# A grouped attention kernel: the second pass of a group written out on VectorE, the last network a group later, loop bounds in registers

### Which function is being tuned?

```python
B, T, E = 2048, 200, 64; N = 12500     # the tables have 12500 rows, and ids beyond them mean the last row
user_emb = user_table[user_id]
q = tag_table[target_tag]
target_artist_emb = artist_table[target_artist]
keys = tag_table[hist_tags] + artist_table[hist_artists]
qx = jnp.broadcast_to(q[:, None, :], keys.shape)
att_in = jnp.concatenate([qx, keys, qx - keys, qx * keys], axis=-1)
h = prelu(jnp.einsum('bti,oi->bto', att_in, att_w0) + att_b0, att_a0)     # 256 -> 80
h = prelu(jnp.einsum('bti,oi->bto', h, att_w1) + att_b1, att_a1)          # 80 -> 40
score = (jnp.einsum('bti,oi->bto', h, att_w2) + att_b2)[..., 0]
score = jnp.where(jnp.arange(T)[None, :] < seq_lengths[:, None], score, -1e9)
att = jax.nn.softmax(score, axis=1)
hist_att = jnp.einsum('bt,bte->be', att, keys)
feat = jnp.concatenate([user_emb, q, target_artist_emb, hist_att], axis=1)
z = prelu(feat @ mlp_w0.T + mlp_b0, mlp_a0)                               # 256 -> 128
z = prelu(z @ mlp_w1.T + mlp_b1, mlp_a1)                                  # 128 -> 64
return jax.nn.sigmoid((z @ mlp_w2.T + mlp_b2)[:, 0])
```

### Which lines change?

- DVE: `setup` is split into `setup_ids` and `setup_slots`. The second pass of a group (`second`) is written out, with both halves and the first two `extract`s of the next group placed within it; the loop starts at the third pass, inside an `If`. A part of what every `extract` wrote (`slot_open`, `slot_pair`) is written once per group in `setup_slots` for up to 408 slots: three small operations leave each `extract`, and three wider ones come into the setup, while `either` and its reduction give way to one operation.
- Last network: all of group g-2's is computed in the first pass of group g (and the start of the second, on DVE). On TensorE and ScalarE its five matrix steps now stand between the first pass's own steps. It has its own PSUM bank `p_m`; the two `p_1` tiles share one.
- Registers: ScalarE and DVE carry the bounds of the passes and the slots from group to group (`move_on`) and load those of the next one in `look_ahead`. On ScalarE that stands after `queries(g + 1)`, ahead of the loop.

```diff
+        p_1s = ps("p_1s", [P, SLOTS * PAIRS])
+        p_1 = [p_1s[:, k * PAIRS:(k + 1) * PAIRS] for k in range(SLOTS)]
...
+                first, end, r = bounds(act, from_, until, slots)
                 lift_first(0, g, r, first)
                 if before:
                     relu0(1, first - 1)
                 step(0, first, g)
+                if older:
+                    mlp_features(g - 2)
                 if before:
                     relu1(1, first - 1)
                 lift_first(1, g, r, first)
                 relu0(0, first)
                 if older:
+                    mlp_x0(g - 2)
+                users(g + 1)
+                step(1, first, g, first - 1 if before else None)
+                if older:
+                    mlp_x1(g - 2)
+                relu1(0, first)
+                if older:
                     mlp_exp(g - 2)
-                step(1, first, g)
-                if before:
-                    exp(first - 1)
-                relu1(0, first)
-                users(g + 1)
-                if before:
-                    mlp_features(g - 1)
                 queries(g + 1)
-                if before:
-                    mlp_x0(g - 1)
+                look_ahead(g)
                 with act.Fori(first + 1, end) as i:
                     lift_next(0, g, r, first, i)
                     relu0(1, i - 1)
@@ -725,24 +755,30 @@
                     relu0(0, i)
                     step(1, i, g, i - 1)
                     relu1(0, i)
+                move_on()
 
...
             def group(g, first, end, before, older):
                 turn(0, first)
+                if older:
+                    mlp_features(g - 2)
                 if before:
                     layer1(1, first - 1)
                 layer0(0, first)
+                if older:
+                    mlp_layer0(g - 2)
                 if before:
                     layer2(1, first - 1)
+                users(g + 1)
+                turn(1, first)
                 if older:
-                    mlp_layer2(g - 2)
-                turn(1, first)
+                    mlp_layer1(g - 2)
                 layer1(0, first)
                 layer0(1, first)
                 if older:
+                    mlp_layer2(g - 2)
+                queries(g + 1)
+                layer2(0, first)
+                if older:
                     spread(g - 2)
-                layer2(0, first)
-                users(g + 1, g - 1 if older else None)
-                if before:
-                    mlp_features(g - 1, 3)
-                queries(g + 1, before)
-                if before:
-                    mlp_layer0(g - 1, 3)
-                    mlp_layer1(g - 1)
                 with pe.Fori(first + 1, end) as i:
                     step(0, i, (1, i - 1))
                     step(1, i, (0, i))
...
+
+            def setup_slots(g, into, r):
+
+
+
+
+                dve.wait_ge(s_planned, 1)
+                dve.wait_ge(s_pairs, g + 1)
+                dve.tensor_tensor(copies[:, :], row_meta[:, LEFT:LEFT + 1], n_pairs[:, :], ALU.add).then_inc(s_copies, 1)
+                dve.tensor_scalar(slot_pair[:, bass.ds(half(g, 0, 1), CODES // 2)], slot_ids[:, 0:CODES // 2],
+                                  n_pairs[:, 0:1], None, ALU.is_lt).then_inc(s_copies, 1)
+                opens = slot_open[:, bass.ds(column(g, 0, 1), CODES)]
+                dve.wait_ge(s_planned, 1)
+                dve.wait_ge(s_ceiling, g + 1)
+                dve.tensor_scalar(opens, slot_ids[:, :], row_meta[:, UNITS:UNITS + 1], ceiling[:, 0:1],
+                                  ALU.is_lt, ALU.mult).then_inc(s_copies, 1)
+                dve.tensor_copy(slot_open[:, bass.ds(column(g, 0, 0), PASS)], zeros[:, 0:PASS]).then_inc(s_copies, 1)
+                dve.wait_ge(s_planned, 1)
                 dve.wait_ge(s_joined, 4 * g + 4)
                 dve.tensor_tensor((codes_0, codes)[into][:, :], coded[:, :], some[:, :], ALU.mult).then_inc(s_codes, 1)
-                dve.wait_ge(s_not_last, g + 1)
-                dve.tensor_tensor(copies[:, :], row_meta[:, LENGTH:LENGTH + 1], not_last[:, :], ALU.subtract) \
-                    .then_inc(s_copies, 1)
-                dve.tensor_copy(slot_open[:, bass.ds(column(g, r, 0), PASS)], zeros[:, 0:PASS]).then_inc(s_copies, 1)
-                dve.wait_ge(s_copies, 2 * g + 2)
+                dve.wait_ge(s_copies, 4 * g + 4)
                 dve.wait_ge(s_planned, 1)
                 dve.tensor_copy(slot_times[:, bass.ds(cell(g, 0), 1)], copies[:, :])
                 dve.tensor_scalar(slot_open[:, bass.ds(column(g, r, 0), 1)], copies[:, :], 0.0,
-                                  ceiling[into][:, 0:1], ALU.is_gt, ALU.mult).then_inc(s_setup, 1)
+                                  ceiling[:, 0:1], ALU.is_gt, ALU.mult).then_inc(s_opened, 1)
+                evens_ = opens.rearrange("p (n s) -> p n s", s=2)[:, :, 0]
+                dve.wait_ge(s_planned, 1)
+                dve.wait_ge(s_opened, g + 1)
+                dve.scalar_tensor_tensor(evens_, slot_ids[:, 0:CODES // 2], n_pairs[:, 0:1], evens_,
+                                         ALU.is_ge, ALU.mult).then_inc(s_setup, 1)
 
             def extract(g, n, into):
 
                 left = (codes_0, codes)[into]
-                dve.reg_add(made, made, 1)
                 dve.wait_ge(s_planned, 1)
                 dve.wait_ge(s_setup, g + 1)
                 dve.wait_ge(s_slots_0, cuts_0)
                 dve.wait_ge(s_slots, cuts)
+                dve.wait_ge(s_cut, made)
                 dve.max(top[:, :], left[:, :]).then_inc(s_top, 1)
                 dve.reg_add((cuts_0, cuts)[into], (cuts_0, cuts)[into], 1)
+                dve.reg_add(made, made, 1)
+                dve.wait_ge(s_planned, 1)
                 dve.wait_ge(s_top, made)
                 dve.tensor_copy(top_int[:, :], top[:, :]).then_inc(s_whole, 1)
                 dve.match_replace(left[:, :], top[:, :], left[:, :], 0.0).then_inc(s_cut, 1)
-                opens = slot_open[:, bass.ds(column(g, 0, n + 1), PASS)]
-                evens_ = top[:, :].rearrange("p (n s) -> p n s", s=2)[:, :, 0]
-                dve.tensor_scalar(opens, top[:, :], 0.0, ceiling[into][:, 0:1], ALU.is_gt, ALU.mult).then_inc(s_shut, 1)
-                dve.tensor_scalar(slot_pair[:, bass.ds(half(g, 0, n + 1), PASS // 2)], evens_, float(ROW_SPAN), None,
-                                  ALU.is_ge)
                 dve.wait_ge(s_planned, 1)
                 dve.wait_ge(s_whole, made)
                 dve.tensor_scalar(slot_rows[:, bass.ds(column(g, 0, n + 1), PASS)], top_int[:, :], ROW_SPAN - 1, None,
-                                  ALU.bitwise_and)
-                dve.wait_ge(s_cut, made)
-                dve.wait_ge(s_shut, made)
-                opens = opens.rearrange("p (n s) -> p n s", s=2)[:, :, 0]
-                dve.scalar_tensor_tensor(opens, evens_, float(ROW_SPAN), opens, ALU.is_lt, ALU.mult) \
-                    .then_inc((s_slots_0, s_slots)[into], 1)
+                                  ALU.bitwise_and).then_inc((s_slots_0, s_slots)[into], 1)
...
-            def group(g, first, end, before, older):
-                r = first_slots(dve, g)
+            from_, until, next_until, slots, next_slots, ago, ago_slots = (
+                dve.alloc_register(name)
+                for name in ("from_", "until", "next_until", "slots", "next_slots", "ago", "ago_slots"))
+
+            def look_ahead(g):
+
+                dve.reg_mov(next_until, end_of(dve, g + 1))
+                dve.reg_mov(next_slots, first_slots(dve, g + 1))
+
+            def move_on():
+                dve.reg_sub(ago, until, from_)
+                dve.reg_add(ago, ago, -1)
+                dve.reg_mov(ago_slots, slots)
+                dve.reg_mov(from_, until)
+                dve.reg_mov(until, next_until)
+                dve.reg_mov(slots, next_slots)
+
+            def fresh(g, first, before):
+
+                if before:
+                    dve.wait_ge(s_carried, first + 1)
+                    dve.wait_ge(s_group, g)
+                dve.wait_ge(s_planned, 1)
+                dve.memset(score[:, PASS:PASS + 1], HUGE).then_inc(s_state, 1)
+                dve.tensor_copy(held[:, bass.ds((first % 2) * (PASS + 1) + PASS, 1), :]
+                                .rearrange("p a e -> p (a e)"), zeros[:, 0:W]).then_inc(s_state, 1)
+                dve.wait_ge(s_planned, 1)
+                dve.wait_ge(s_state, 2 * (g + 1))
+
+            def last_pass():
+
+                return (dve.snap(ago, min_val=1, max_val=PASSES), dve.snap(ago_slots, min_val=0, max_val=PASS - LEAD))
+
+            def group(g, before, older):
+                first, end, r = bounds(dve, from_, until, slots)
+                if before:
+                    n_ago, r_ago = last_pass()
+                second = first + 1
                 fill_first(0, g, first)
                 if before:
-                    ago = first - 1 - since(g - 1)
```

(150 more changed lines are left out.)

151 lines of the change are left out of this document (80 added, 71 removed).

### What did one profiled run look like?

One profiled execution on the slowest core, in us unless ns is written; L12 is line 12 of the kernel. 1 busy time (PEld: TensorE's weight loads), 2 busy tenths in 40 slices (PEclk: granted clock), 3 DMA queues, 4 the chain that ended last, 5 costly groups with the idle time before them and its releaser, 6 DMA issues.

```text
span 1563.1 us, 23820 instructions
## 1 busy us (share of the span) xinstructions
PE 1152.6 (74%) x3593; PEld 583.7 (37%) x3594; DVE 1138.9 (73%) x3489; ACT 772.6 (49%) x2086; POOL 910.4 (58%) x966
## 2 busy tenths in 40 slices
PE   0014788788879978878877878889787978777775
PEld 0001333344434434434433433444344434343433
DVE  3816888777777777767777777677777777767766
ACT  2403455445545645645545545545454545445442
POOL 7533666647747737765756647647474647446420
PEclk9998555555555555655556556555555555555555
DMA  7871111411111111111111101102011202011110
GB/s 273 223 299 22 24 23 24 32 17 27 27 24 26 27 22 24 26 30 20 26 29 24 33 14 26 32 16 34 14 27 25 32 15 35 15 27 31 25 20 1
DMA packets 83746, 66.15 MB, mean 42 GB/s; under 512 B 60118, under 2 KB 66902, under 8 KB 82966
## 3 DMA queue, kind: packets, MB, share of 16 engines
q0 software_dynamic: 31232, 35.52, 12.7%
q1 hardware_dynamic: 51730, 24.05, 6.0%
q10 hardware_dynamic: 772, 6.47, 1.0%
HBM read 53.82 MB, written 18.04 MB: 46 GB/s over the span
## 4 chain that ended last, share of the span: by engine, by line
DVE 20%; PE 19%; issue 18%; POOL 13%; DMA 9%; DVEq 7%; ACT 4%; SPq 2%; ACTq 1%; POOLq 0%
POOL got L542 12%; PE p L772 8%; DMA got<-bank,stage 6%; PE p_t L766 5%; PE p L779 5%; DVE part L1187 4%; ACT neg L643 3%; DVE keys L1139 3%; DMA stage<-slot_rows 2%; DVE keys L1145 2%; DVEq L349 2%; DVE held L1194 1%; DVEq L1173 1%; DVE top L1113 1%; ACT prob L651 1%
## 5 line engine op out<-in xcount | busy, mean ns | idle before, releaser
L542 POOL DMA_INDIRECT got<-bank,stage x832 | 794.4, 955 | 529.1 <-issue 254.1
L772 PE MATMUL p<-keys_t,w_keys 128*81 128x512 f32 x480 | 459.2, 1059 | 36.0 <-ACT keys_t L619 35.3
L1157 DVE SCALAR_TENSOR_TENSOR hid<-neg,coslopes,p 81x512 f32<-81x512 f32 x480 | 292.1, 609 | 111.3 <-ACT neg L643 56.3
L766 PE MATMUL p_t<-ident,keys 128*128 128x128 f32 x960 | 252.9, 415 | 139.1 <-DVE keys L1145 138.9
L789 PEld LDWEIGHTS p_s<-w,hid 128*128 128x128 f32 x960 | 233.0, 305 | 276.6 <-issue 276.3
L779 PE MATMUL p<-hid,w 81*64 81x256 f32 x960 | 254.5, 628 | 12.2 <-DVE hid L1157 11.9
L643 ACT ACTIVATE neg<-p 81x512 f32<-81x512 f32 x240 | 141.5, 589 | 198.9 <-PE p L772 198.6
L766 PEld LDWEIGHTS p_t<-ident,keys 128*128 128x128 f32 x960 | 178.8, 224 | 157.7 <-DVE keys L1145 157.4
L789 PE MATMUL p_s<-w,hid 128*128 128x2 f32 x960 | 196.2, 309 | 14.1 <-DVE hid L1157 13.8
L619 ACT ACTIVATE keys_t<-p_t 128x512 f32<-128x512 f32 x240 | 141.3, 589 | 72.2 <-PE p_t L766 71.7
L772 PEld LDWEIGHTS p<-keys_t,w_keys 128*81 128x81 f32 x480 | 79.7, 224 | 209.5 <-issue 209.5
(11 more groups left out here) (165 smaller groups left out, 870.9 us busy)
## 6 DMA issues: line engine op xcount, KB each, us to landing
got<-bank,stage POOLq DMA_INDIRECT x832
bank<-main SPq DMA_DIRECT2D x2, 3104.0 KB
group_row<-sorted_rows SPq DMA_DIRECT2D x17, 204.0 KB
stage<-slot_rows SPq DMA_DIRECT2D x208, 2.0 KB
row_sb<-hist SPq DMA_DIRECT2D x4, 800.0 KB, 27.8
bank<-tag_table SPq DMA_DIRECT2D x1, 3125.0 KB
bank<-artist_table SPq DMA_DIRECT2D x1, 3125.0 KB
main<-tag_table ACTq DMA_DIRECT2D x1, 3104.0 KB
```

The lines of the kernel that those rows point to most:

```text
L542: pool.indirect_dma_start(out=tile[k][:, t, :], out_offset=None, in_=bank, in_offset=bass.IndirectOffsetOnAxis(ap=by[k][:, t:t + 1].bitcas ...
L766: mm = pe.transpose(p_t[k][:, t * P:(t + 1) * P], keys[k][:, t, :], ident[:, :])
L772: pe.matmul(p_0[k][0:X0, :], w_keys[:, :], keys_t[k][:, :], start=False, stop=True, skip_group_check=True).then_inc(s_l0[k], 1)
L1157: dve.scalar_tensor_tensor(hid, neg, coslope, x, ALU.mult, ALU.add).then_inc(done, 1)
```

### What were the times without the change?

| what | value |
|---|---|
| device time, median of 3 (lowest, highest) | 1563.07 us (1560.72, 1564.83) |
| the profiled execution | 1565.03 us, its span 1563.1 us |
| busy share of the span: PE (TensorE) | 74% |
| DVE | 73% |
| POOL (GpSimd) | 58% |
| ACT (ScalarE) | 49% |
| granted TensorE clock, mean | 0.588 of full speed |
| chain that ended last, by engine | DVE 20%, PE 19%, issue 18%, POOL 13%, DMA 9%, DVEq 7% |

### What did the forecast say?

Gathers and the ring from keys through TensorE were taken to fill loop passes; the boundary was to decide: 33.1 against 31.3 us, 15 times, 27 us more, less some in the first group, about 20: 1582 us, range 1538 to 1604.

### Did it help?

Faster: a run takes 0.8% less time than it did.

The changed kernel takes 1550.34 us (median of 5, 1549.07 to 1554.69), the one before 1563.49 us in the same comparison. The ratio is 0.992, with the interval 0.990 to 0.993: 13 us faster, where 19 us slower was forecast. The profiled execution has a span of 1548.5 us, the one before 1563.1 us.

What follows compares the result with a forecast made beforehand.

Steps and rivals of the forecast that it cites:

- nothing is gained in the loop: Loop passes: stay at 10.2 us; the `extract`, about half a microsecond shorter, only lengthens a 0.28 us wait for ScalarE.
- DVE's idle time of 1.64 us: Group entry: DVE's wait for a lift before the first fill, counted in the 31.3 us price to beat.
- The reason given: Group entry: ScalarE's 1.45 us without work (register loads) and a piece of the last network delayed the lift.
- setup and second pass, overlapped on DVE: After the first pass's reduction: fill, setup, extracts and second pass shrink from 18.5 to about 16.3 us, nearly all busy DVE.
- ScalarE's loads would hold up the second pass's lift: First pass on ScalarE: next queries and four register loads, 0.4 to 0.5 us each, come before the second pass's lift.
- the second pass's start: Group boundary: DVE, done with the first pass at about 12.9 us, would get the second pass's lift at 16.8 us.
- 2.8 us more on TensorE for the last network's steps: First pass: the last network's steps, formerly in the setup's shade, now stand between the matmuls and cost 2.8 us.
- the sum: Group boundary: 16.8 plus 16.3 is 33.1 us against 31.3, times 15: 27 us more.
- the 31.3 us of before: Group boundary before the change: 29.7 us on two passes after a wait of 1.64 us; the price to beat.
- a way to be faster: If loads and network's steps cost little: second pass starts at 13.5 us, boundary 29.8 us, kernel 1540 us; faster 0.33.

### Why was the prediction wrong?

The forecast was 1582 us, 19 us slower; measured were 13 us faster (1550.3 against 1563.5 us). The main cause of the measured gain is that neither VectorE (DVE) nor ScalarE loads the bounds of a group from memory at the group's entry any more. In groups 1 to 13 the entries took 159.4 us before and 135.7 us with the change, 23.7 us less. DVE had stood there without work for 1.61 to 1.85 us at each of 14 entries, 23.5 us in all, and in the changed kernel it doesn't at the first 13 of them. Both engines' loads had to go for that. On DVE's side the rows of the kernel before show it: in ten of the 14 entries ScalarE's lift (its copy of the gathered rows, for which DVE's fill of the keys waits) was done 0.14 to 0.73 us ahead of the fill, and DVE, which had its own three loads there, started 1.61 to 1.67 us after its last work all the same. On ScalarE's side an experiment shows it: with ScalarE's four loads alone put back at the entry, the 13 entries took 161.8 us, DVE starting within 0.04 us of the lift. No run puts DVE's loads back alone.

The second pass written out on DVE brought none of the gain. With it put back into the loop the kernel took 1543.3 us, 7 us less. Its worth was eaten by ScalarE's loads in their new place, right ahead of the lift that the second pass waits for: with them spread over the first pass, where ScalarE waits for TensorE anyway, the kernel took 1516.4 us, and with the loads spread but the second pass in the loop 1544.8 us. Without the loads in its way the overlap is worth 28 us.

Point by point:

- That nothing is gained in the loop was right: its passes in groups 1 to 14 took 629.7 us before and 627.3 us after. Half a microsecond less in each `extract` (the top-8 search) ends in a longer wait for ScalarE, 0.66 us instead of 0.28; with the masks written in every extract again the kernel took 5 us more, 3 of them in group 0.
- That a group's entry would lose DVE's idle time of 1.64 us was right in size: 23.5 us over 14 entries are 1.68 us each. The reason given, that ScalarE's loads and a piece of the last network delayed the lift, holds for four of the 14 entries only. In the others DVE's own loads, of which the prediction doesn't speak, set the time. That the change took these away too made the term come out right, and that was luck.
- That setup and second pass, overlapped on DVE, would take about 16.3 us nearly without idle time was right: 16.1 us from second to third fill, with DVE busy for 14.9 us of them in the group shown.
- That ScalarE's loads would hold up the second pass's lift was right, and their price of 0.4 to 0.5 us each was too low: the four took 2.63 us, and DVE waited 2.86 us there. Spreading them shortened the first passes by 33.9 us, 2.4 us each.
- The step that failed is the second pass's start, put at 16.8 us from the group's first fill: the first pass's matmuls as in the rows of before, 2.8 us more on TensorE for the last network's steps, then the next queries and the loads. It was 14.6 us (204.5 us over 14). With that the sum was 2.2 us a group too high, 31 us over 14 groups, about the whole distance from 1582 to 1550 us. Against the 31.3 us of before, a boundary then took 30.7 us (14.6 and 16.1) and not 33.1. I had priced TensorE's steps of the first pass at the durations of the half clock that stood in the rows of before. With the change the granted clock in the first passes of groups 1 to 14 was 0.64 to 0.83, against 0.50 to 0.69 before. In the group shown, layer 0's last matmuls took 1.06 us and not 2.00, the second transposes 0.60 and not 1.09, and the next queries were ready 11.0 us from the first fill, where my sum had them at about 14.5. Added up over TensorE's steps of that first pass, each against the same step at the half clock before, the shorter durations come to between 3.5 and 4 us. The loads, longer than thought, took a part of it back.
- The prediction had named a way to be faster: loads and network's steps both cheap, the second pass from 13.5 us, 1540 us in all. Half of it came about. With the network's steps between its matmuls DVE was through with the first pass 11.2 us from its first fill, as before the change, and not 12.9; the loads were not cheap.

That the clock explains the gap isn't shown by an experiment. It is read from the two traces, and from how the first passes of one and the same kernel differ. In the changed kernel the first passes of groups 2 to 14 have the same 40 matmuls each, which kept TensorE busy for 8.27 to 9.56 us, and the windows (from 1 us behind the first fill to the second fill) were 12.96 to 14.18 us long: some 0.9 us more length for each us more of busy time. The shortest of them and the longest:

```profile
894.13:907.09 12.96, 8.28 (x40) 4.82 (x40) 6.48 (x17) 6.66 (x23) 3.11 (x4) 0.76 0.06 11
1311.16:1325.34 14.18, 9.55 (x40) 5.89 (x40) 6.59 (x17) 6.87 (x24) 3.78 (x4) 0.74 0.07 12
```

In the kernel with extra transposes on TensorE a first pass took 12.3 us at a granted clock of 1.00 and 15.4 us at 0.77. As an estimate that goes beyond the range seen, the first pass of the group shown would have taken about 17.4 us at the half clock (its 14.06 us, and 0.9 times 3.7 us), near the 16.8 us of the sum. A first pass of the changed kernel at 0.50 throughout was not seen: extra transposes meant to bring it about went with a higher clock instead. The nearest to it is group 1, which has fewer matmuls (31), in two other kernels. With ScalarE's loads behind the loop its first pass had 0.50 and took 11.7 us, and with the loads spread over the first pass it had 0.69 and took 10.6 us.

The two views of the clock gap are these windows of one group's first pass, before (its setup included) and after (bounds, length, busy time of TensorE, its weight loads, DVE, ScalarE, GpSimd, granted clock, DMA share, GB/s):

```profile
1010.10:1028.60 18.50, 13.07 (x40) 7.28 (x40) 13.65 (x49) 7.52 (x22) 2.34 (x3) 0.50 0.04 6
```

```profile
996.40:1009.50 13.10, 8.33 (x40) 4.83 (x40) 6.54 (x18) 6.79 (x24) 3.73 (x4) 0.76 0.08 13
```

Each window has 40 matmuls, 38 of them of the same kinds (the other two are steps of the last network). They kept TensorE busy for 13.07 us before and for 8.33 us after.

### What carries over to other kernels?

A register load on an in-order engine is a wait like any other: place it where that engine waits for another anyway, and never between a result and the step that the busiest engine needs next. Spreading four of them over places where ScalarE waited was worth 34 us here, more than the whole change. Before an idle time is put down to the engine that a row names, compare the end of that engine's instruction with the start of the one that waited: 0.03 us between them is a release, 0.69 us is not, and then the cause lies in instructions that have no row, such as the register loads here. When work is overlapped, look at the first thing that the moved-up work needs and at what stands ahead of it on the engine that delivers it. And durations of TensorE taken from rows at one granted clock don't carry over to a stretch whose pauses the change moves: give the sum for both levels.

### What did the hardware show that I had not expected?

- Four register loads with their additions cost ScalarE 2.63 us, some 0.66 us each, where nothing hid them, and 3.28 us together with the loop's end and the moves at the entry, where the changed kernel without the loads has 0.77 us.
- These loads have no row and show only as idle time, "issue" on ScalarE. In the kernel before, DVE's own (three at an entry) were hidden under the name of another engine, 1.64 us `<-ACT`, in ten of 14 entries. At the entry to group 1, with ScalarE's lift done 0.26 us before DVE's reduction, DVE still stood without work for 0.99 us ("issue").
- TensorE's granted clock did not go with how busy TensorE was. In five passes of the loop of the changed kernel it was busy for 46.18 of 50.30 us and had 0.50 (1.2 GHz) throughout, while the first pass, busy for 8.33 of 13.10 us, had 0.76, a mix of both levels. The loop's window:

```profile
1025.60:1075.90 50.30, 46.18 (x138) 23.20 (x139) 37.18 (x102) 28.57 (x78) 37.00 (x40) 0.50 0.15 26
```

- With twelve extra small transposes in the pauses of a first pass, and two in each pass of the loop, the clock in the first passes of groups 2 to 14 was 0.77 to 1.00 (0.74 to 0.83 without them, one execution each), while eight of twelve stretches of the loop stayed at 0.50. The Trainium skill's page "TensorE: Matmul & The Clock Gate" ("What's actually happening") has the clock at the full 2.4 GHz once TensorE is busy and at half of it when it has been idle. The loop above does not agree with that, and what the clock follows in this kernel is left open.
